# Order of the first loads and products, and the last q tiles in 64-row products

## The diff under test

The first pair's k weights are loaded by themselves, ahead of the third image chunk, and its q weights after the fourth; all w_qk loads go in halves of one side. ScalarE splits k before the group norm's scale is ready and q after the first four normalisations, and the V weights after all of them. GpSimd takes the low part of the first k weights. TensorE begins with both k tiles and ends with K01. In duos 5 and 6 (and 9 and 10) the two q tiles of a pair are made together in matmuls with 64 rows: in the first turn each tile gets one half of the rows, in the second the other, and both leave PSUM after the second. In units 10, 12, 18 and 20 the maxima are taken one head at a time.

```diff
--- before.py
+++ after.py
@@ -63,6 +63,8 @@
 }
 for _n, _tile in enumerate(QK_ORDER[7:]):
     FILL[4 + _n] = ([_tile], [])
+ROW_PAIRS = {5: (("Q", 2, 0), ("Q", 2, 1)), 9: (("Q", 3, 0), ("Q", 3, 1))}
+assert all([FILL[duo][0][0], FILL[duo + 1][0][0]] == list(tiles) for duo, tiles in ROW_PAIRS.items())
 FILL[13] = ([("W", 0), ("W", 1)], [])
 EARLY_H = {14: [(0, (0, 1, 2))], 15: [(1, (0, 1, 2))]}
 
@@ -92,6 +94,14 @@
 BANK = dict(BANK_USERS)
 
 
+HEAD_BY_HEAD = [2 * duo + 2 * turn for duo in ROW_PAIRS for turn in range(2)]
+
+
+def maxima_until(k, h):
+
+    return k + h + sum(n < k for n in HEAD_BY_HEAD) if k in HEAD_BY_HEAD else k + sum(n < k for n in HEAD_BY_HEAD)
+
+
 def bank_user_before(user):
     n = [t for t, _ in BANK_USERS].index(user)
     earlier = [t for t, bank in BANK_USERS[:n] if bank == BANK[user]]
@@ -100,6 +110,10 @@
 
 def tiles_of(kind, duo, place):
 
+    if kind == "QK" and duo in ROW_PAIRS:
+        return []
+    if kind == "QK" and duo - 1 in ROW_PAIRS:
+        return list(ROW_PAIRS[duo - 1])
     return [t for t in FILL.get(duo, ([], []))[place] if (t[0] == "V") == (kind == "V") and t[0] != "W"]
 
 
@@ -153,7 +167,7 @@
 DEEP = 3
 LAST_PARTS = (slice(0, HALF // 2), slice(HALF // 2, HALF))
 
-WARM_UP = (3, 2, 9)
+WARM_UP = (3, 2, 6)
 
 
 SCALED_BY_ACT = (0, 1, 2, 3, 7)
@@ -219,7 +233,7 @@
         x_in = place("x_in", 160, [P, CH, L])
         raw_p = place("raw_p", 160, [P, CH, C])
         nf4_q = place("nf4_q", 168, [P, CH, C], I32)
-        raw_qk = place("raw_qk", 176, [P, PAIRS, CH, 2 * P])
+        raw_qk = place("raw_qk", 176, [P, PAIRS, 2, CH, P])
         a_sb = place("a_sb", 160, [P, 2, CH, L], F32R)
         a_whole = place("a_whole", 176, [P, CH, L])
         wffn = place("wffn", 160, [P, 2, CH, C], F32R)
@@ -289,6 +303,7 @@
 
         const_loaded, x_loaded, qk_loaded = sem("const_loaded"), [sem(f"x_loaded{i}") for i in range(CH)], [
             sem(f"qk_loaded{i}") for i in range(PAIRS)]
+        k0_loaded = sem("k0_loaded")
         wv_loaded, bv0_loaded, wp_loaded, const1_loaded = (sem(n) for n in (
             "wv_loaded", "bv0_loaded", "wp_loaded", "const1_loaded"))
         nf4_q_loaded, nf4_scale_loaded, wkv_loaded, rows1_loaded = (sem(n) for n in (
@@ -358,13 +373,15 @@
                 sp.dma_start(x_in[:, i, :], x[i, :, :]).then_inc(x_loaded[i], 16)
             sp.dma_start(gmat[:, :], group_mean).then_inc(const_loaded, 16)
             sp.dma_start(bias0[:, :, :], vectors0).then_inc(const_loaded, 16)
-            sp.dma_start(x_in[:, 2, :], x[2, :, :]).then_inc(x_loaded[2], 16)
-            sp.dma_start(raw_qk[:, 0, :, :], w_qk[0, :, :, :]).then_inc(qk_loaded[0], 16)
-            sp.dma_start(x_in[:, 3, :], x[3, :, :]).then_inc(x_loaded[3], 16)
+            sp.dma_start(raw_qk[:, 0, 1, :, :], w_qk[0, 1, :, :, :]).then_inc(k0_loaded, 16)
+            for i in range(2, CH):
+                sp.dma_start(x_in[:, i, :], x[i, :, :]).then_inc(x_loaded[i], 16)
+            sp.dma_start(raw_qk[:, 0, 0, :, :], w_qk[0, 0, :, :, :]).then_inc(qk_loaded[0], 16)
             sp.dma_start(raw_v[:, :, :], w_v).then_inc(wv_loaded, 16)
             sp.dma_start(bv0_rows[:, :], b_v0.partition_broadcast(P)).then_inc(bv0_loaded, 16)
             for pair in range(1, PAIRS):
-                sp.dma_start(raw_qk[:, pair, :, :], w_qk[pair, :, :, :]).then_inc(qk_loaded[pair], 16)
+                for side in range(2):
+                    sp.dma_start(raw_qk[:, pair, side, :, :], w_qk[pair, side, :, :, :]).then_inc(qk_loaded[pair], 16)
             sp.dma_start(cst[:, :, :], consts).then_inc(const1_loaded, 16)
             sp.dma_start(bias1[:, :, :], vectors1).then_inc(const1_loaded, 16)
 
@@ -433,7 +450,7 @@
 
                 if t[0] in "QK":
                     kind, pair, half = t
-                    pe.wait_ge(qk_hi, 2 * pair + 2)
+                    pe.wait_ge(qk_hi, 1 if (kind, pair) == ("K", 0) else 2 * pair + 2)
                     if 1 in passes:
                         pe.wait_ge(qk_split, 2 * pair + (1 if (kind == "Q") == (pair > 0) else 2))
                     n = 0 if kind == "Q" else P
@@ -452,6 +469,23 @@
                 if CH - 1 in chunks and 2 in passes:
                     mm.then_inc(ready[tile_count(t)[0]], 1)
 
+            def row_pair(tiles, turn):
+
+                pair = tiles[0][1]
+                if turn == 0:
+                    for t in tiles:
+                        pe.wait_ge(*left_bank(bank_user_before(t)))
+                    pe.wait_ge(qk_split, 2 * pair + 1)
+                steps = [(c, a, m) for c in range(CH) for a, m in SPLITS]
+                for at, (c, a, m) in enumerate(steps):
+                    for h in range(2):
+                        t = tiles[h ^ turn]
+                        rows = slice(HD * h, HD * (h + 1))
+                        mm = pe.matmul(tile_ps[BANK[t]], wqk[pair][rows, a, c, 0:P], xn[rows, m, c, cols(t[2])],
+                                       start=(turn == 0 and at == 0), stop=(turn == 1 and at == len(steps) - 1))
+                if turn == 1:
+                    mm.then_inc(ready["QK"], 2)
+
             def scores(k):
                 pair, s = k // SC, k % SC
                 if s % 4 == 0 and k > 0:
@@ -542,29 +576,31 @@
             group_spreads(0)
             warm_up(WARM_UP[2])
 
-            prologue(three, 0, 0)
-            prologue(three[:1], 0, 1)
+            for n in range(2):
+                prologue(three[:1], 0, n)
+                prologue([last], 0, n)
+            for n in range(2):
+                prologue(three[:1], 1, n)
+                prologue([last], 1, n)
             group_means(1)
-            prologue(three, 1, 0)
-            prologue(three[:1], 1, 1)
+            for c in range(2):
+                prologue(three[1:], c, 0)
             group_spreads(1)
             for c in range(2):
                 prologue(three[1:], c, 1)
             for c in range(2):
-                for n in range(2):
-                    prologue([last], c, n)
-            for c in range(2):
-                prologue(three, c, 2)
+                prologue(PROLOGUE, c, 2)
             for c in range(2, CH):
                 for n in range(2):
                     prologue(three, c, n)
+            prologue(three, 2, 2)
+            prologue(three[:2], 3, 2)
             for c in range(2, CH):
-                prologue(three, c, 2)
-            for c in range(2):
+                for n in range(2):
+                    prologue([last], c, n)
+            prologue(three[2:], 3, 2)
+            for c in range(2, CH):
                 prologue([last], c, 2)
-            for c in range(2, CH):
-                for n in ALL_PASSES:
-                    prologue([last], c, n)
 
             for duo in range(DUOS):
                 first, second = FILL.get(duo, ([], []))
@@ -574,6 +610,10 @@
 
                         fill_tile(t, WHOLE, (0, 1))
                         fill_tile(t, WHOLE, (2,))
+                    elif duo in ROW_PAIRS:
+                        row_pair(ROW_PAIRS[duo], 0)
+                    elif duo - 1 in ROW_PAIRS:
+                        row_pair(ROW_PAIRS[duo - 1], 1)
                     else:
                         fill_tile(t, WHOLE)
                 for j, chunks in EARLY_H.get(duo, ()):
@@ -787,11 +827,17 @@
 
         @block.scalar
         def _(act):
+            def qk_weight_high(pair, side):
+                if pair == 0:
+                    act.wait_ge(k0_loaded if side == 1 else qk_loaded[0], 16)
+                else:
+                    act.wait_ge(qk_loaded[pair], 32)
+                nc.scalar.activation(wqk[pair][:, HI, :, side * P:(side + 1) * P], raw_qk[:, pair, side, :, :], ACT.Copy,
+                                     scale=(Q_SCALE, 1.0)[side]).then_inc(qk_hi, 1)
+
             def split_qk_weights(pair):
-                act.wait_ge(qk_loaded[pair], 16)
-                for n, scale in ((0, Q_SCALE), (P, 1.0)):
-                    nc.scalar.activation(wqk[pair][:, HI, :, n:n + P], raw_qk[:, pair, :, n:n + P], ACT.Copy, scale=scale)\
-                        .then_inc(qk_hi, 1)
+                for side in range(2):
+                    qk_weight_high(pair, side)
 
             def qk_tile(t):
                 kind, pair, half = t
@@ -826,8 +872,6 @@
                     act.wait_ge(a_raw, 2 * pair + half + 1)
                     nc.scalar.activation(a_sb[:, HI, pair, cols(half)], a_whole[:, pair, cols(half)], ACT.Copy).then_inc(a_hi, 1)
 
-            split_qk_weights(0)
-
             def normalised(c, dst, half):
                 return nc.scalar.activation(dst, x_in[:, c, cols(half)], ACT.Identity, scale=g_scale[:, c:c + 1], bias=g_shift[:, c:c + 1])
 
@@ -841,21 +885,18 @@
             def xn_whole(n):
                 normalised(n // 2, xn_scaled[:, n // 2, cols(n % 2)], n % 2).then_inc(x_scaled_act, 1)
 
+            qk_weight_high(0, 1)
             act.wait_ge(gn_chain, GN_STEPS)
-            xn_high(0)
-            xn_high(1)
```

(56 more changed lines are left out.)

## The program it belongs to

```python
# layer 0, per image: x is (512, 1024)
xn  = group_norm(x, 32 groups) * w + b
q, k, v = split(w_qkv @ xn + b_qkv)          # 8 heads of 64 channels
weight  = softmax over t of (q * s)[:, t] . (k * s)[:, s]
x   = x + w_proj @ (weight applied to v) + b_proj
# layer 1, on tokens: linear attention with softmax over k, then two products
t   = t + attention(layer_norm(t));  t = t + (layer_norm(t) @ dequant_nf4(qidx, scales).T) @ W.T
```

## The kernel as it stood

| | |
|---|---|
| time, median of 3 runs | 359.71 us (359.51 to 392.09) |
| profiled execution, its own time | 359.56 us |
| span of the profiled execution | 357.7 us, all cores 356.4 to 357.7 |
| TensorE busy | 342.0 us (96%) |
| VectorE, ScalarE, GpSimd busy | 267.0, 176.4, 169.9 us |

### Profiler output for the unedited kernel

How to read it: one execution, slowest core, us unless ns; L and a number is a source line. 1 busy time by engine, 2 the same in 40 slices (tenths; PEclk the granted TensorE clock), 3 DMA queues, 4 the chain that set the end, 5 groups by cost and what they waited for, 6 DMA issues and landing times.

```text
span 357.7 us, 5244 instructions; the slowest of 8 cores (356.4 to 357.7 us)
## 1 busy us (share of the span) xinstructions
PE 342.0 (96%) x1778; PEld 231.2 (65%) x1778; DVE 267.0 (75%) x409; ACT 176.4 (49%) x423; POOL 169.9 (48%) x296
## 2 busy tenths in 40 slices
PE   1999999999999999999999999999999999999996
PEld 1776666575455555555444467788887778878775
DVE  3777756667788777788787599959994375489886
ACT  1577555533786668766767934603181332114200
POOL 0024244665776667676554414967750500057450
PEclk9999999999999999999999999999999999999999
DMA  7857000000006000000730015000003000000033
GB/s 191 255 201 238 1 2 0 1 2 0 0 3 229 8 0 1 3 0 0 222 73 3 1 57 179 2 0 0 2 0 119 0 3 0 2 0 0 2 117 117
DMA packets 5209, 18.18 MB, mean 51 GB/s; under 512 B 960, under 2 KB 1472, under 8 KB 4288
## 3 DMA queue, kind: packets, MB, share of 16 engines
q1 hardware_dynamic: 5184, 17.86, 15.6%
HBM read 15.76 MB, written 2.10 MB: 50 GB/s over the span
## 4 chain that ended last, share of the span: by engine, by line
PE 70%; DVE 8%; issue 6%; POOL 6%; ACT 6%; DMA 3%; SPq 1%; DVEq 0%; POOLq 0%; ACTq 0%
PE fill L413 17%; PE pv_ps L413 13%; PE scores L470 12%; PE scores L413 11%; PE fill L483 8%; PE pv_ps L483 6%; POOL total L1582 4%; DMA raw_qk<-in_w_qk 3%; DVE neg_max L1026 2%; ACT probs L871 2%; DVE centred_t L1211 1%; PE pv_ps L645 1%; ACT xn L832 1%; DVE scaled L1382 1%; ACT centred_t L914 1%
## 5 line engine op out<-in xcount | busy, mean ns | idle before, releaser
L871 ACT ACTIVATE probs<-scores,neg_max 128x512 f32<-128x512 f32 x128 | 86.3, 688 | 55.1 <-DVE neg_max L1026 54.9
L1026 DVE TENSOR_REDUCE neg_max<-scores 128x2 f32<-128x1024 f32 x64 | 76.4, 1216 | 25.7 <-PE scores L470 25.7
L470 PE MATMUL scores<-qq,kk 64*128 64x512 f32 x384 | 54.2, 410 | 1.2 <-ACT probs L871 1.1
L470 PEld LDWEIGHTS scores<-qq,kk 64*128 64x128 f32 x384 | 33.3, 184 | 27.0 <-issue 13.2
L413 PE MATMUL pv_ps<-xn,wqk 128*128 128x512 f32 x120 | 31.4, 397 | 0.0
L483 PE MATMUL pv_ps<-probs,vs 128*64 128x512 f32 x128 | 30.1, 601 | 0.8 <-POOL vs L1515 0.6
L483 PE MATMUL fill<-probs,vs 128*64 128x512 f32 x128 | 29.8, 600 | 0.1
L1489 POOL TENSOR_TENSOR max_shift<-joint_max,neg_max 128x4 f32<-128x4 f32 x32 | 10.4, 323 | 37.7 <-DVE joint_max L1033 37.6
L413 PEld LDWEIGHTS pv_ps<-xn,wqk 128*128 128x128 f32 x120 | 22.1, 188 | 7.4 <-issue 3.0
L1582 POOL TENSOR_TENSOR total<-tok 128x512 f32<-128x512 f32 x4 | 6.9, 1714 | 41.4 <-DVE tok L1387 28.7
L871 ACT ACTIVATION_READ_ACCUMULATOR probs<-scores,neg_max 128x1 f32 x128 | 26.1, 204 | 0.0
(11 more groups left out here) (194 smaller groups left out, 645.0 us busy)
## 6 DMA issues: line engine op xcount, KB each, us to landing
x_in<-in_x SPq DMA_DIRECT2D x4, 512.0 KB, 7.5
raw_qk<-in_w_qk SPq DMA_DIRECT2D x4, 512.0 KB, 16.8
wkv_raw<-in_w_kv SPq DMA_DIRECT2D x1, 2048.0 KB, 9.5
x_res<-in_x SPq DMA_DIRECT2D x4, 512.0 KB, 6.5
out<-tok SPq DMA_DIRECT2D x7, 256.0 KB, 2.1
raw_v<-in_w_v SPq DMA_DIRECT2D x1, 1024.0 KB, 12.9
raw_p<-in_w_proj SPq DMA_DIRECT2D x1, 1024.0 KB, 7.0
nf_q<-in_qidx SPq DMA_DIRECT2D x1, 1024.0 KB, 9.3
```

The lines of the kernel that those rows point to most:

```text
L470: mm = pe.matmul(s_ps[half][:, cols(h)], kk[rows, pair % 2, a, s * P:(s + 1) * P], qq[rows, pair % 2, m, cols(half)], start=(n == 0), stop ...
L871: nc.scalar.activation(probs[at][:, h, cols(half)], s_ps[half][:, cols(h)], ACT.Exp, bias=neg_max[:, at, half, h:h + 1], accum_out=row_sum ...
L1026: nc.vector.tensor_reduce(neg_max[:, k % DEEP, half, :], s_ps[half][:, :].rearrange("p (h n) -> p h n", h=2), AX_X, ALU.max, negate=True). ...
```

## Expected

The prediction took TensorE to bound the attention part and ScalarE the start. It summed 359.7 - 0.9 (start) + 0.85 (row products) to about 359.6 us, put at 359.5 us, range 358.6 to 360.6.

## Timing with the edit

Run time went down by 0.66%.

The changed kernel takes 357.33 us (median of 5 runs, 357.18 to 357.75) against 359.71 us before. The ratio is 0.9934, 95% interval [0.9918, 0.995]: 2.4 us faster. The profiled execution has its slowest core at 355.4 us (before 357.7), all cores between 354.2 and 355.4. TensorE is busy 338.9 us instead of 342.0. The granted clock is 1.00 in both.

The account below looks back on a forecast made before the run.

Parts of the forecast that it names:

- the row products' price: Middle stretch, q tiles: a turn of 24 row products takes 0.21 us more than a q tile, four times, +0.85 us.
- The forecast of 3.18 us a turn: Row products on TensorE: a turn of 24 takes 12 pairs at 0.265 us, against 2.97 us for a q tile.
- That TensorE doesn't wait for the maxima: Attention part: maxima taken head by head free ScalarE sooner, but TensorE doesn't wait there; no time was counted for it.
- The start: Reordered weight loads and splits bring the first scores 0.9 us sooner, most of which survives: -0.9 us.
- The first steps: Start: k split ends before normalising can begin, q split follows four normalisations, first product comes at least 1.15 us sooner.
- the first scores: End of the start on TensorE: first scores, at 28.54 us before the change, come 0.9 us sooner.
- The second group's scale: Start, normalisation: the scale of the second group should come about 0.6 us sooner.
- TensorE is the bound in the middle stretch: Attention part: scores, one weight tile and the next scores follow each other in the chain of waits without a gap.
- the two banks wanted at once: First turn of row products: copies freeing its two banks end at 98.03 us, before the tile begins at 99.12; no wait.
- The forecast way to a slower kernel: Middle stretch: two tiles leaving at once delay VectorE's maxima and the scores, waits swallow the early gain: 361.0 us; no separate chance.

## Looking back

### Why the prediction was wrong, point by point

The forecast was 359.5 us (358.6 to 360.6), no change; the measured time is 357.33 us, 2.4 us less than before.

**The main cause of the gain: passages between 64-row and 128-row products.** TensorE lost about 0.22 us each time it passed from one to the other. The old q tile was a whole-array fill between two sets of 64-row scores, two passages; the changed kernel makes two such tiles together in two turns of 64-row pairs, and such a turn has none. Four duos, 8 passages, 1.8 us. By the median span of the cores at full clock the change is worth 2.2 us (357.0 to 354.8). Putting one whole product into the middle of each turn cost 1.8 us of it (354.8 to 356.6), six in a row 1.9, two apart 3.7. With the row products undone the kernel took 359.1 us, with them alone 358.2 us, its median core span 1.9 us less than before.

The Trainium skill, "TensorEngine Tiling (Array Packing)", section Key Properties, says "Changing tiling mode (not just tile) drains the TensorE". The traces agree that each such change costs time, and put 0.22 us beside it: 1.59 us for six score pairs with a passage before them, 1.36 us without. They also show that the first weight load of the new shape begins together with its product (both at 99.05 us in the kernel before), where without a passage it begins 0.2 us ahead (98.28 against 98.51 in the changed one). One load takes 0.18 to 0.19 us. Whether TensorE has to empty itself first, or only this load is no longer hidden, no run tells apart.

**The step that failed** was the row products' price, forecast at +0.85 us. It took 1.59 us for 12 score products as a rate of 0.265 us a pair, and 2.97 us for 12 whole products as 0.248 each. Both stretches hold a passage at their beginning: 1.59 = 0.22 + 6 x 0.229, and 2.97 = 0.22 + 12 x 0.229. At the true rate a turn is 12 x 0.229 = 2.75 us, which the trace has. The forecast of 3.18 us a turn scaled the passage along with the six pairs and so held it twice, where the turn has none; and it missed that the following scores also lose theirs (1.36 us). A term called +0.85 was -1.8 us. With the start overestimated besides, the forecast came out near no change instead of 2.4 us faster.

**That TensorE doesn't wait for the maxima,** so that taking them head by head gains nothing, held for the old timing and failed for the new. With shorter turns the exponentials have less time before their banks are wanted. With the maxima of both heads taken together the chains of two cores have a wait of 0.02 to 0.04 us in such a duo, and where the clock was full it lost 0.3 us by it, more than half of the 0.45 us that a turn brings: the weight load of the scores' second half was due before ScalarE's fourth exponential had ended. Taking them head by head keeps the gain; how much in the time of the whole kernel is known only from 8 core spans (1.65 us).

**The start, forecast at -0.9 us, was over-sized:** it is worth 0.3 us by core spans and 0.6 us by the times (with the row products undone, 359.1 us against 359.7). The first steps came as said. Over the eight cores of the profiled runs, that of the kernel before and that with the row products undone, both of which begin to warm TensorE at 7.39 us (medians), the first product moved from 14.46 to 13.23 us. But the first scores, forecast 0.9 us sooner, moved from 27.73 to 27.29, 0.44 us. The second group's scale, expected 0.6 us sooner, was ready at 19.31 and 19.30. The changed kernel's timeline suggests why: its statistics are there at 15.74 us, but the matmul of the means stands behind the products of the second chunk, which wait for ScalarE, so the deviations begin at 17.12 us (16.62 before). Moving the V split out of the normalisations ended them 0.95 us sooner (23.23 to 22.28), of which 0.44 us was left at the first tile's evacuation (25.54 to 25.10), and 0.30 at the last (29.70 to 29.40); the second V split, 1.05 us on ScalarE, stands ahead of that last evacuation in both kernels. These reasons are read from traces; no run took them apart.

**What held:** TensorE is the bound in the middle stretch, so time saved on it there is saved in the kernel; and the two banks wanted at once are free in time (copies end at 97.57 us, the turn begins at 98.68). The forecast way to a slower kernel, that two tiles evacuated together hold up the maxima and with them TensorE, didn't occur: the chain of waits has no gap there.

### What to carry to other kernels

Where work of different array shapes alternates on TensorE, divide each stretch's time into a fixed cost and a rate before scaling it: compare stretches of different length, or the same operation behind different neighbours. Small fills between row-tiled products are worth cutting into the same row shape, if two of them can share the array and both their banks are free in time. When a bound engine's stretch gets shorter, read anew how much slack the engines that free its banks have, and measure it up to the weight load and not up to the product; a wait of 0.02 us in the chain cost 0.3 here.

### What the runs showed of the hardware

- A passage between 64-row pairs and 128-row products, moving 512 columns at a granted clock of 1.00, costs 0.19 to 0.24 us in either direction, for one whole product or six between them. Away from passages a pair and a whole product both take about 0.23 us.
- A wait that lengthens the chain by 0.02 us made the six products behind it take 0.96 us instead of 0.68: the weight load, otherwise hidden, came after the wait.
- The cores of one execution differ in when their input lands. TensorE's first warm-up product, which waits for the second image chunk, began between 6.66 and 8.20 us in one execution of the kernel before, and between 5.88 and 8.29 us with the row products alone, where the core of 8.29 was also the slowest.
